# Unread f16 products in TensorE's waits, a reordered lead-in, and the modulation's columns between units of the matrix exponentials

## The diff under test

- Ahead of the first products TensorE runs 12 unread 128x128 products of `ident`. `keep_clock` takes its operands from `w_inh` and gets a bank and a count: 10 such products in the lead-in before "j" of chunk 0, 26 at slot -11, and 8 to 16 in slots 5, 6 and 11 (into `misc`), 18, 20 and 21 and in slot 5 of each later chunk with a back part (into `hp[0]`). In some of them TensorE first waits for the bank.
- Before slot 0 stand 5 units of the exponentials instead of 8; slots 0, 3 and 12 get 3 instead of 2.
- VectorE makes both halves of W_in, straight after its load, which has a semaphore of its own. ScalarE made the upper one.
- GpSimd forms `h1l` ahead of the sum of slot 3, not behind it.
- The modulation's 8 columns are made after the units of slot 0, three columns at a time (`mod_part`), and no longer in one piece at slot 1.
- The first product of `hidden` waits for `s_xn` at 4m + 2, not 4m + 4; the logits now wait for 4c + 4.

```diff
--- before.py
+++ after.py
@@ -150,7 +150,7 @@
             return t[:].rearrange("p (k c) -> p k c", k=2)
 
         s_ld_x = [sem(f"s_ld_x{i}") for i in range(NC)]
-        s_ld_c = sem("s_ld_c"); s_ld_mod = sem("s_ld_mod"); s_ld_in = sem("s_ld_in"); s_ld_attn = sem("s_ld_attn")
+        s_ld_c = sem("s_ld_c"); s_ld_mod = sem("s_ld_mod"); s_ld_in = sem("s_ld_in"); s_ld_win = sem("s_ld_win"); s_ld_attn = sem("s_ld_attn")
         s_ld_mod2 = sem("s_ld_mod2"); s_ld_ln = sem("s_ld_ln"); s_put_row = sem("s_put_row"); s_ld_row = sem("s_ld_row"); s_row_col = sem("s_row_col"); s_row_t = sem("s_row_t"); s_ld_ffn = sem("s_ld_ffn"); s_ld_g1 = sem("s_ld_g1"); s_ld_gens = [sem(f"s_ld_gens{i}") for i in range(NROT)]
         s_ld_eb2 = sem("s_ld_eb2"); s_ld_wa = [sem(f"s_ld_wa{i}") for i in range(2)]; s_ld_we = [sem(f"s_ld_we{i}") for i in range(NE)]
         s_ld_stage = [sem(f"s_ld_stage{i}") for i in range(2)]
@@ -202,7 +202,7 @@
             MISC += [(s0 + 2, LATE, "t", c, s_h1, 2 * c + 2), (s0 + 3, LATE, "j", c, s_xs, 2 * c + 2),
                      (s0 + 9, EARLY, "d", c, s_d_raw, 4 * c + 4), (s0 + 9, LATE, "bc", c, s_bcf, c + 1)]
             if c == 0:
-                MISC += [(s0 + 17, LATE, "mod", c, s_row_col, 1), (s0 + 20, LATE, "mod_t", c, s_row_t, 1)]
+                MISC += [(s0 + 16, LATE, "mod", c, s_row_col, 1), (s0 + 20, LATE, "mod_t", c, s_row_t, 1)]
             s0 = NS * c
             MISC += [(s0 + 12, AMID, "g", c, s_gv, 2 * c + 2)]
             s0 = NS * (c + 1)
@@ -255,8 +255,8 @@
         UNITS = [(rd, i) for rd in range(NR) for i in range(NROT)]
         FILL, CHAIN = {}, {NS + 2 + j: (j,) for j in range(NROT)}
         left = list(UNITS)
-        for slot, count in [(-11, 2), (-10, 2), (-3, 1), (-2, 1), (-1, 2)] \
-                + [(slot, 3 if slot % 3 else 2) for slot in range(NS + 2)]:
+        for slot, count in [(-11, 1), (-2, 3), (-1, 1)] \
+                + [(slot, 3 if slot % 3 or slot in (0, 3, 12) else 2) for slot in range(NS + 2)]:
             FILL[slot], left = FILL.get(slot, []) + left[:count], left[count:]
         assert not left
 
@@ -378,7 +378,7 @@
             with nc.allow_non_contiguous_dma(reason="small parameters, once"):
                 ld(s_ld_x[0], xr[:, 0, :, :], tok(0, X))
                 ld(s_ld_mod, wmod_sb[:, :, 0:2 * D], a["L0_wmod"][:, 0:2 * D].rearrange("(k p) n -> p k n", p=P))
-                ld(s_ld_in, win_sb.rearrange("p (k c) -> p k c", k=KD), a["L0_attn_W_in"].rearrange("(k p) n -> p k n", p=P))
+                ld(s_ld_win, win_sb.rearrange("p (k c) -> p k c", k=KD), a["L0_attn_W_in"].rearrange("(k p) n -> p k n", p=P))
                 ld(s_ld_in, b_in[:], colk(a["L0_attn_b_in"]))
                 ld(s_ld_in, conv_w[:], a["L0_attn_conv_w"].rearrange("(k p) o t -> p k (o t)", p=P))
                 ld(s_ld_in, conv_b[:], colk(a["L0_attn_conv_b"]))
@@ -440,7 +440,7 @@
             sp.wait_ge(s_out[0], 16 * NC // 2)
             sp.wait_ge(s_out[1], 16 * (NC // 2 - 1 + NT))
 
-        N_LD_MOD2, N_LD_IN, N_LD_ATTN, N_LD_G1, N_LD_FFN = 16, 16 * 4, 16 * 12, 16 * 2, 16 * 10
+        N_LD_MOD2, N_LD_IN, N_LD_ATTN, N_LD_G1, N_LD_FFN = 16, 16 * 3, 16 * 12, 16 * 2, 16 * 10
         N_ROW = 8
         N_CONST = 7 + 2 * (NE - 1) + 3
 
@@ -547,6 +547,10 @@
                     G.tensor_tensor(dts[:, f % 2, :, :], dts[:, f % 2, :, :], th[:], ALU.add).then_inc(s_dt, 1)
                 if b is not None and n in (2, 3, 4):
                     rstd(mv_b, rs_b, s_b_stat, 12 * b + 4 * (n - 1), s_b_rstd, 6 * b + 2 * (n - 2))
+                if n == 3 and f is not None and f > 0:
+                    g.wait_ge(s_h1, 2 * f + 2)
+                    wait(g, s_g_pe, f - 1)
+                    G.tensor_tensor(h1l[:, f % 2, :, :], th[:], h1h[:, f % 2, :, :], ALU.subtract).then_inc(s_h1l, 1)
                 if sc is not None and slot < STEPS - 1:
                     i = NS * sc + n
                     g.wait_ge(s_hc, i + 1)
@@ -555,10 +559,6 @@
                     else:
                         g.wait_ge(s_y, i)
                     G.tensor_tensor(y[:, sc % 2, :, :], y[:, sc % 2, :, :], product(i), ALU.add).then_inc(s_y, 1)
-                if n == 3 and f is not None and f > 0:
-                    g.wait_ge(s_h1, 2 * f + 2)
-                    wait(g, s_g_pe, f - 1)
-                    G.tensor_tensor(h1l[:, f % 2, :, :], th[:], h1h[:, f % 2, :, :], ALU.subtract).then_inc(s_h1l, 1)
                 for pj in pieces_at(slot):
                     g.wait_ge(s_hi, pj + 1)
                     hi_w, lo_w = piece_target(pj)
@@ -641,6 +641,9 @@
                     pe.wait_ge(MISC[i - 1][4], MISC[i - 1][5])
                 else:
                     pe.wait_ge(s_mod_a, 2)
+                if use == "j" and c == 0:
+                    pe.wait_ge(s_win_hi, 1)
+                    keep_clock(u_bank, 10)
                 if use == "t":
                     pe.wait_ge(s_f_hat, NT * c + NT)
                     for k in range(KD):
@@ -672,11 +675,6 @@
                     last.then_inc(s_d_pe, 1)
                 elif use == "mod":
                     pe.wait_ge(s_ld_mod2, N_LD_MOD2)
-                    for j in range(8):
-                        for k in range(KD):
-                            last = M(misc[:, j:j + 1], wmod2_sb[:, k, j * P:(j + 1) * P], cTs[:, k, :],
-                                     start=(k == 0), stop=(k == KD - 1))
-                    last.then_inc(s_row_pe, 1)
                 elif use == "mod_t":
                     TR(misc[0:8, 0:P], mod2_col[:], ident[:]).then_inc(s_row_pe, 1)
                 elif use == "bc":
@@ -704,6 +702,7 @@
                             last = TR(misc[:, k * CH + t * P:k * CH + (t + 1) * P], xb[:, t, k * P:(k + 1) * P], ident[:])
                     last.then_inc(s_x_t, 1)
                 elif use == "logits":
+                    pe.wait_ge(s_xn, 4 * c + 4)
                     for t in range(NT):
                         for k in range(KD):
                             last = M(misc[:, t * 8:t * 8 + NE], xnT[:, k, t * P:(t + 1) * P], gate_w[:, k, :],
@@ -733,6 +732,14 @@
                         last = M(misc[:, 0:D1], naT[:, t, k, :], rot[:, k, :], start=(k == 0), stop=(k == KD - 1))
                     last.then_inc(s_nr_pe, 1)
 
+            def mod_part(u):
+                for j in range(3 * u, min(3 * u + 3, 8)):
+                    for k in range(KD):
+                        last = M(misc[:, j:j + 1], wmod2_sb[:, k, j * P:(j + 1) * P], cTs[:, k, :],
+                                 start=(k == 0), stop=(k == KD - 1))
+                if u == 2:
+                    last.then_inc(s_row_pe, 1)
+
             def smalls(slot, at_place):
                 for i, use, c in misc_uses(slot, at_place):
                     small(i, use, c)
@@ -742,7 +749,7 @@
                 p = 2 * hidden_place(m, j) + half
                 wait(pe, s_gelu, PAIRS * m + p - 1)
                 if p == 0:
-                    pe.wait_ge(s_xn, 4 * m + 4)
+                    pe.wait_ge(s_xn, 4 * m + 2)
                     pe.wait_ge(s_v_ev, 2 * NROT)
                 if m == 0 and half == 0:
                     pe.wait_ge(s_hi, j + 1)
@@ -794,18 +801,39 @@
                     elif at_half == half:
                         second(m, o, range(ME))
 
-            def keep_clock():
-                for _ in range(16):
-                    M(hp[0][:, 0:CH], w1h[:, 0, 0:P], w1h[:, 1, 0:CH], start=True, stop=True)
+            def keep_clock(bank, count):
+                for _ in range(count):
+                    M(bank[:, 0:CH], w_inh[:, 0, 0:P], w_inh[:, 1, 0:CH], start=True, stop=True)
+
+            IDLE_MISC = {5: (12, s_row_t, 1), 6: (8, s_row_t, 1), 11: (14, s_bcf, 2)}
+
+            def keep_clock_in(slot, n, b):
+                if slot in IDLE_MISC:
+                    count, s, value = IDLE_MISC[slot]
+                    pe.wait_ge(s, value)
+                    keep_clock(misc, count)
+                if slot in (NS + 2, NS + 4):
+                    pe.wait_ge(*round_taken(NR - 1, 0))
+                    keep_clock(hp[0], 16 if slot == NS + 2 else 8)
+                if n == 5 and b is not None:
+                    if b == 0:
+                        pe.wait_ge(*round_taken(NR - 1, 0))
+                    keep_clock(hp[0], 16)
 
             def fill(slot):
-                for rd, i in units_at(slot):
+                if slot == -11:
+                    keep_clock(u_bank, 26)
+                for u, (rd, i) in enumerate(units_at(slot)):
                     exp_unit(rd, i)
+                    if slot == 0:
+                        mod_part(u)
                 for j in chain_at(slot):
                     chain_round(j)
 
 
             pe.wait_ge(s_const, 3)
+            for _ in range(12):
+                M(u_bank[:, 0:P], ident[:], ident[:], start=True, stop=True)
             pe.wait_ge(s_mod_v, 2)
             pe.wait_ge(s_ld_mod, 16)
             for j in range(4):
@@ -827,8 +855,7 @@
```

(17 more changed lines are left out.)

## What the kernel has to compute

```python
def _L0_attn_ref(x, ...):                      # Mamba block, one batch row: 1024 x 256
    x_ssm, x_gate = jnp.split(x @ W_in + b_in, 2, axis=-1)
    x_conv = silu(causal_depthwise_conv(x_ssm, conv_w, conv_b))      # 4 taps
    Bm, Cm = jnp.split(x_conv @ W_bc + b_bc, 2, axis=-1)             # 16 states
    dt = softplus(x_conv @ W_dt + b_dt)
    A = -exp(A_log)
    # scan over time: h = h * exp(dt A) + (dt x) B ;  y = sum_n h C + x D
    out = (y * silu(x_gate)) @ W_out + b_out
    return layernorm(out + x) * ln_g + ln_b
def _L0_ffn_ref(x, ...):
    xn = layernorm(x) * ln_g + ln_b
    abel = gelu(xn @ aw1 + ab1) @ aw2 + ab2
    nonabel = moe(xn)                          # 6 experts, top 2
    for i in range(4): nonabel = nonabel @ expm(gens[i])   # 256 x 256 each
    gate = sigmoid(concat([abel, nonabel]) @ gc_w + gc_b)
    return x + abel * (1 - gate) + nonabel * gate
mod = (silu(c) @ wmod).reshape(8, 6, 1, 256)   # sa, ca, ga, sb, cb, gb
h = layernorm(x) * (1 + ca) + sa
x = x + ga * _L0_attn_ref(h, ...)              # ga, gb kept at least 0.25 from 0
h = layernorm(x) * (1 + cb) + sb
x = x + gb * _L0_ffn_ref(h, ...)
```

## The kernel as it stood

| | |
|---|---|
| time, median of 3 | 441.61 us (441.6 to 443.41) |
| profiled execution: time / span of its slowest core | 443.74 us / 441.9 us |
| spans of cores 0, 1, 4, 5 | 441.9, 439.4, 440.3, 441.9 us (clock 0.897, 0.897, 0.891, 0.894) |
| spans of cores 2, 3, 6, 7 | 425.3, 427.3, 423.4, 426.3 us (clock 0.959, 0.955, 0.970, 0.963) |
| busy: TensorE, VectorE, ScalarE, GpSimd (core 5) | 89%, 71%, 56%, 40% |

### One profiled run, no edit

How to read it: one execution, slowest core, us unless ns; L and a number is a source line. 1 busy time by engine, 2 the same in 40 slices (tenths; PEclk the granted TensorE clock), 3 DMA queues, 4 the chain that set the end, 5 groups by cost and what they waited for, 6 DMA issues and landing times. The chain is left out here.

```text
span 441.9 us, 6613 instructions; the slowest of 8 cores (423.4 to 441.9 us)
## 1 busy us (share of the span) xinstructions
PE 393.0 (89%) x2233; PEld 325.5 (74%) x2233; DVE 312.5 (71%) x596; ACT 249.1 (56%) x563; POOL 178.6 (40%) x182
## 2 busy tenths in 40 slices
PE   3779937987996779999999999998999999999994
PEld 3558736775875567778888887886787888888883
DVE  2428999857788879479798949999799947203014
ACT  1458335988974864974478477656356350462511
POOL 2002244796794643336545424663243613003000
PEclk9999869798987767888888888999899999999999
DMA  7776503543210000000000000000000000000000
GB/s 153 197 223 59 161 1 85 159 128 122 92 37 0 0 2 0 1 1 1 1 1 1 1 1 26 0 1 0 2 1 1 26 0 1 0 1 24 1 0 27
DMA packets 21998, 17.01 MB, mean 39 GB/s; under 512 B 9662, under 2 KB 19020, under 8 KB 21964
## 3 DMA queue, kind: packets, MB, share of 16 engines
q1 hardware_dynamic: 21692, 16.58, 14.4%
q10 hardware_dynamic: 272, 0.00, 0.0%
HBM read 15.53 MB, written 1.05 MB: 38 GB/s over the span
## 5 line engine op out<-in xcount | busy, mean ns | idle before, releaser
L557 POOL TENSOR_TENSOR y<-y,ring 128x512 f32<-128x512 f32 x63 | 81.6, 1296 | 92.4 <-DVE ring L1351 91.8
L782 PE MATMUL ep<-we,hid 128*128 128x256 f32 x384 | 93.6, 401 | 0.8 <-DVE na L1246 0.8
L1005 ACT ACTIVATE hid<-hp,b 128x256 f32<-128x256 f32 x128 | 53.8, 471 | 71.3 <-PE hp L759 71.3
L759 PE MATMUL hp<-xn,w1h 128*128 128x256 f16 x512 | 89.2, 288 | 3.0 <-issue 2.7
L782 PEld LDWEIGHTS ep<-we,hid 128*128 128x128 f32 x384 | 75.8, 202 | 12.7 <-DVE na L1246 1.3
L1345 DVE TENSOR_TENSOR_SCAN ring<-ring,state,u_bank 128x256 f32<-128x256 f32 x96 | 68.2, 735 | 4.6 <-issue 0.2
L759 PEld LDWEIGHTS hp<-xn,w1h 128*128 128x128 f16 x512 | 52.2, 104 | 13.8 <-issue 4.2
L903 ACT ACTIVATE ring<-dts,neg_a 128x256 f32<-128x256 f32 x128 | 54.9, 497 | 2.3 <-POOL dts L547 0.8
L759 PE MATMUL hp<-xn,w1l 128*128 128x256 f16 x256 | 52.2, 288 | 0.0
L1339 DVE TENSOR_TENSOR u_bank<-dtx,bc_bank 128x512 f32<-128x512 f32 x64 | 44.0, 688 | 11.1 <-PE bc_bank L635 11.0
L1351 DVE TENSOR_TENSOR ring<-ring,bc_bank 128x512 f32<-128x512 f32 x64 | 43.9, 686 | 2.2
(11 more groups left out here) (235 smaller groups left out, 613.7 us busy)
## 6 DMA issues: line engine op xcount, KB each, us to landing
stg<-in_L_ffn_ew_dram SPq DMA_DIRECT2D x6, 512.0 KB, 4.2
we<-in_L_ffn_ew_dram SPq DMA_DIRECT2D x6, 512.0 KB, 6.2
xr<-in_L_attn_x_dram SPq DMA_DIRECT2D x4, 256.0 KB, 11.0
we<-in_L_wmod_dram SPq DMA_DIRECT2D x1, 1024.0 KB, 12.2
stg<-in_L_ffn_aw_dram SPq DMA_DIRECT2D x2, 512.0 KB, 10.7
wa<-in_L_ffn_aw_dram SPq DMA_DIRECT2D x2, 512.0 KB, 11.5
out_dram<-nr SPq DMA_DIRECT2D x3, 256.0 KB, 2.1
ring<-in_L_wmod_dram SPq DMA_DIRECT2D x1, 512.0 KB, 5.7
```

The lines of the kernel that those rows point to most:

```text
L557: G.tensor_tensor(y[:, sc % 2, :, :], y[:, sc % 2, :, :], product(i), ALU.add).then_inc(s_y, 1)
L759: last = M(o, wpart[:, k, ms], xpart[:, k, :], start=(i == 0), stop=(i == 5))
L782: last = M(bank, hidden_t[:, (j0 + kk // ME) % 4, kk % ME, t * P:(t + 1) * P], w[:, w0 + kk, :], start=(kk == 0), stop=(kk == nk - 1))
L1005: last = A(hidden_t[:, j % 4, 2 * half + tile, :], src, ACT.Gelu, bias=b1[:, h:h + 1], scale=1.0 / WS)
```

## Expected

No single engine bounds the changed part: VectorE nearly full from 40 to 80 us, TensorE from 80, gapless at 0.81 from 200. Sum 3 + 3 + 2.5 - 1 = 7.5 us, so 434.0 us, 427 to 442 at 8 in 10.

## Timing with the edit

New time over old: 1.0156, so slower.

The change made the kernel slower: 448.73 us, median of 7 runs (447.77 to 449.22), against 443.22 us for 7 runs of the kernel before; the ratio is 1.0156, 95% interval 1.0116 to 1.0197. That ratio is of the fast runs alone, leaving out those in which one die ran slower at a lower clock, so it is not the quotient of the two medians (1.0124). The forecast was 434.0 us, between 427 and 442. Of the added products, the 12 of `ident` are f32 and the others f16.

The account below looks back on a forecast made before the run.

Parts of the forecast that it names:

- 3 us won in the lead-in: Lead-in: three units fewer ahead of the first spread at 35.07 and earlier scaling of W_in give 3 us.
- 3 us of the wait for h1l: Chunk 0: forming h1l first removes most of TensorE's 7.3 us wait; 3 us counted, as VectorE is full there.
- 2.5 us from a better clock: Stretches at 0.55, 0.69 and 0.76: better clock gives 2.5 us in all; full clock in the second, 3.1.
- 1 us lost to the added products: Unread products and new waits for misc cost 1 us where TensorE would not have waited.
- right behind four units: Lead-in: dt's product starts at 27.10, behind four units begun at 18.33, two of them taking 5.16 us.
- The forecast's own way to the other side: VectorE paces chunk 0; added products and 0.81 from 110 us or earlier cost 3 to 4: 445 us; slower 0.12.
- the one stretch that the forecast called bound by TensorE: From 80 us, second low-clock stretch: TensorE 9.24 us busy at granted 0.69; full clock worth 3.1 us.
- The late part should stay as it is: From 200 us: slowest core's TensorE busy without a gap at granted 0.81; earlier gains reach the end undiminished.

Follow-up runs that it names:

- the first experiments: Set 1 of two sets on different chips; the kernel before, run again there unchanged (13 runs), took 443.28 us, high cores 427.7, held cores 440.1.

## Afterwards

### Why the prediction was wrong

**What the forecast said.** 434.0 us: 3 us won in the lead-in (fewer units ahead of the first spread, W_in ready sooner), 3 us of the wait for h1l, 2.5 us from a better clock, 1 us lost to the added products. (The four terms give 434.1.) Measured: 448.73 us for 443.22.

**The step that failed: units leaving the lead-in were booked as a gain.** The main cause of the slowdown is that three of the 56 units of the matrix exponentials moved from the lead-in, where TensorE has time to spare, into chunk 0, where the engines have little. The kernel before with that one edit took 448.88 us against 442.82; cores that keep the high clock took 435.1 us for 427.7, cores that meet a granted 0.81 on the way 444.4 for 438.4. The changed order of work, without any added unread product, took 450.69 us, and 441.53 us once the units were put back (cores at the high clock 432.1 and 425.6). The whole change with only the units put back was not run.

The forecast looked at the row of dt's product, "right behind four units", and took it that units there delay what follows. They do: with one unit in place of four the product starts 3.3 us sooner (23.32 for 26.58 us). But TensorE then idles 3.2 us for xc, the convolution's output (1.3 to 4.0 over the eight cores), on five cores the clock is at its low level behind that (0.50 granted; dt's product takes up to 3.5 us, not 1.9), and three units instead of two follow before the first spread. (A spread is the pair of products that brings B and C of one step to all partitions.) So in the new order without added products that spread came at 34.7 us with the units moved and at 34.7 with them in place, by the medians of eight cores; the forecast had 3 us there, with W_in. In the changed kernel, with the added products and the 0.81 from 24 us on, it came at 36.2 us, for 34.2 before.

And the forecast never charged the three units to the stretch that received them. A unit of 256-column products takes 1.73 us from start to start at full clock (34.25 to 35.98 us on core 2 of the kernel before), so 5.2 us for three, an estimate. With the units moved in the kernel before, spread 16, the first of chunk 1, came 7.4 us later by the medians of the cores at the high clock (127.7 to 130.7 us for 118.7 to 122.5). TensorE was busy only 2.1 us longer between the first spread and that one (72.57 us for 70.47, at a better clock), VectorE 6.7 us (79.46 for 72.73). VectorE had no more instructions there (112 for 117): they fell together with GpSimd's and took longer. One took 2.39 us for 0.68, and all that were lengthened took 11.9 us more than the shortest of their form, for 3.2 to 4.8 us before, on each of the four cores. The forecast's own way to the other side had VectorE hold the pace of chunk 0, but not that moving work would lengthen VectorE's instructions. That this is what makes three units cost more than 5.2 us is likely by these sizes, and not shown: no run kept GpSimd's work away from VectorE's.

**The wait for h1l: right, and small.** TensorE waits for h1l, the low f16 part of the next chunk's normalised input. The forecast had 7.3 us shrink and counted 3, since VectorE is full there. The wait shrank to 3.9 us in the changed kernel. The new order with the units put back and no added products, which holds this edit, the columns, W_in, hidden and the logits together, runs 2.1 us faster than before on cores that keep the high clock (425.6 for 427.7), and 0.2 us slower on those that don't (438.6 for 438.4). The columns alone, on the kernel before, took 425.8 and 438.0 us. So all that the change wins besides the products is 0 to 2 us, where the forecast had 6. Which of these edits wins it was not measured.

**The clock: half right.** The added products were worth about what the forecast had for the clock. With them the cores that keep the high level take 429.6 us, without them 432.1 (few cores: 6 and 12); the other cores 445.1 for 447.0. That is 2 to 2.5 us, before the 1 us that it charged. That it comes from the clock is not shown: the mean granted clock of the first group is 0.966 with the products and 0.965 without. From 80 to 90 us, the one stretch that the forecast called bound by TensorE, it went from 0.69 to 0.71, with the 0.81 now in it (core 5 before, core 3 after). With zeros for the operands of the lead-in's products, the cores at the high level take 428.1 us, 4 us less than without products.

The terms come near the whole. On the cores that meet 0.81 the units cost 6.0 us, the rest of the order 0.2, and the products give 1.9 back: 4.3 us, where the changed kernel took 5.0 more than before (445.1 for 440.1, the kernel before on the chip of the first experiments). On the cores at the high clock it is 7.4 - 2.1 - 2.5 = 2.8 us, and 1.9 measured (429.6 for 427.7).

**"The late part should stay as it is": wrong, without harm by itself.** The granted 0.81 moved from 119 to 24 us, and from 55% of the cores (114 of 208, those below 0.94) to 50 of 56. The forecast had named an earlier 0.81 as the way to lose, at 445 us, near the measured time, but in the kernel before products and earlier 0.81 together brought no loss: with nothing but the lead-in's products added it has 0.81 from 26 to about 185 us on all cores of its profile and takes 443.7 us for 443.28, with 0.9940 to 1.0028 for the interval of the ratio. The stretch is as long wherever it begins, about 160 us. When it begins early, spread 16 is late (126.7 to 132.1 us for 119.7 to 124.2 on the cores that meet it) and spread 48 is not (274.5 to 283.1 for 280.5 to 284.8). That more cores meet it costs little in this metric too, since the slowest core counts and in 25 of 26 runs of the kernel before at least one core had met it.

The Trainium skill, "TensorE: Matmul & The Clock Gate", section "Seeing it yourself", describes a third state of the clock beside the two levels, 13/16 = 0.8125, set for a whole die when three of its cores run dense products, held while the load lasts, and not tripped by zeros. The 0.81 and the zeros agree: with zeros for the operands of the lead-in's products 4 of 32 cores met it. The rest does not: in the trace before, cores 0, 1, 4 and 5 had it and 2, 3, 6 and 7 had not, half of each die, and it ended after about 160 us while TensorE was busy without a gap (2.00 of 2 us on either side of 280 us). The measurement decides.

### What to carry to other kernels

Work that fills a wait is free, and taking it out of the wait isn't: before moving work off a path, find the stretch that receives it and charge it there, with the engines behind it too (here VectorE's and ScalarE's part of each unit). If the move makes two engines work at the same time that did not before, compare the same instruction in both traces: it may have become longer. An edit that only fills idle time with unread products deserves a run of its own, apart from the reordering that makes room for them; here they were worth 2 us and the new order without them cost 4 to 7 (432.1 for 427.7, 447.0 for 440.1). When the clock of a core depends on an event that comes in some runs and cores only, compare cores by their granted clock before comparing times, and compare several cores, since two of them differ by up to 4 us at spread 16 in one run of one kernel.

### What the runs showed of the hardware

- The granted 0.81 lasted about 160 us wherever it began, on all 38 cores of these nine profiles that met it: 119 to 280 us, 24 to 183 us, 26 to 185 us, 110 to 270 us and others. Shorter stretches at the low level lie inside it. It ended with TensorE fully busy, and no core of these profiled runs met it a second time.
- It came by pairs of cores: 0, 1, 4 and 5 in the kernel before, 2 and 3 alone in the changed kernel without the lead-in's products.
- It hangs on data: 50 of 56 cores with the changed kernel, 4 of 32 with zeros for the operands of the lead-in's products, same shapes and places.
- It goes with 11 to 12 us more for a core in the kernel before (438.4 and 440.1 for 427.7).
- A VectorE instruction of one shape (128x512, f32, all operands in SBUF) took 0.68 us by itself and 2.39 us while GpSimd worked. Between spreads 0 and 16 of 20 cores, no single VectorE instruction took over 1.4 times the shortest of its form without one of GpSimd at the same time.
